# Splitting the adjacency load, reordering GpSimd's weight work, splitting a scan and adding matmuls of zeros in a four-layer kernel

**Profiler page.** One profiled execution on the slowest core, in us unless ns is written; L12 is line 12 of the kernel. 1 busy time (PEld: TensorE's weight loads), 2 busy tenths in 40 slices (PEclk: granted clock), 3 DMA queues, 4 the chain that ended last, 5 costly groups with the idle time before them and its releaser, 6 DMA issues.

```text
span 146.2 us, 2748 instructions; the slowest of 8 cores (143.0 to 146.2 us)
## 1 busy us (share of the span) xinstructions
PE 126.1 (86%) x1036; PEld 88.7 (61%) x1036; DVE 88.3 (60%) x258; ACT 56.7 (39%) x118; POOL 34.6 (24%) x73
## 2 busy tenths in 40 slices
PE   6793999999999699999698877879999988676893
PEld 1252968999677477647387354448875255555462
DVE  0382558989885972344789669770675885631322
ACT  4223502674856344611481110048034255059130
POOL 1070006695116500001770510150130000000010
PEclk9999559999999995559999999999999999999999
DMA  4999998100000000000000000000000000000000
GB/s 126 221 243 326 318 319 288 53 4 2 0 2 4 0 0 4 0 0 4 2 0 0 0 7 0 0 0 0 0 0 4 0 0 4 0 0 4 0 0 18
DMA packets 1573, 7.15 MB, mean 49 GB/s; under 512 B 171, under 2 KB 427, under 8 KB 1195
## 3 DMA queue, kind: packets, MB, share of 16 engines
q1 hardware_dynamic: 1417, 6.72, 15.7%
q10 hardware_dynamic: 144, 0.27, 0.6%
HBM read 6.92 MB, written 0.07 MB: 48 GB/s over the span
## 4 chain that ended last, share of the span: by engine, by line
PE 42%; issue 27%; DVE 15%; DMA 8%; POOL 4%; ACT 1%; SPq 1%; POOLq 0%
PE pp L306 36%; DMA early<-adj 8%; POOL rstd L958 3%; DVE xn L1125 3%; PE pp L369 2%; DVE col L1119 2%; PE pp L590 2%; PE pp L464 1%; DVE early L1119 1%; DVE X L1119 1%; DVE window L1119 1%; DVE st L1331 1%; DVE early L1481 1%; DVE nm L1409 1%; ACT early L805 1%
## 5 line engine op out<-in xcount | busy, mean ns | idle before, releaser
L958 POOL TENSOR_TENSOR rstd<-var,mhalf 128x2 f32<-128x2 f32 (+1 forms) x11 | 7.5, 683 | 80.5 <-DVE var L1125 80.5
L306 PE MATMUL pp<-zeros 128*128 128x512 bf16 x81 | 22.1, 401 | 1.5 <-POOL zeros L960 1.0
L791 ACT ACTIVATE hT<-pp,shf,scl 128x256 f32<-128x256 f32 (+1 forms) x11 | 6.1, 555 | 28.8 <-PE pp L464 28.8
L306 PEld LDWEIGHTS pp<-zeros 128*128 128x128 bf16 x81 | 8.0, 103 | 8.6 <-issue 1.9
L1526 DVE TENSOR_REDUCE nm<-pp 128x1 f32<-128x512 f32 x16 | 10.1, 683 | 2.1 <-PE pp L306 2.1
L939 ACT ACTIVATE window<-pp 128x512 f32<-128x512 f32 x16 | 8.3, 603 | 8.0 <-PE pp L306 8.0
L306 PE MATMUL pp<-hT,w_sb 128*128 128x256 f32 (+1 forms) x48 | 9.9, 353 | 0.0
L306 PEld LDWEIGHTS pp<-hT,w_sb 128*128 128x128 f32 x48 | 7.5, 190 | 2.3 <-ACT hT L791 1.8
L1119 DVE TENSOR_TENSOR X<-pp,Xb 128x256 f32<-128x256 f32 (+1 forms) x8 | 3.1, 390 | 8.8 <-PE pp L306 8.8
L464 PE MATMUL pp<-w_sb,xn 128*128 128x128 f32 x21 | 4.4, 287 | 4.5 <-DVE xn L1125 4.4
L865 ACT ACTIVATE gT<-pp,w_sb 128x256 f32<-128x256 f32 x16 | 7.1, 472 | 1.6 <-PE pp L306 1.6
(11 more groups left out here) (237 smaller groups left out, 266.3 us busy)
## 6 DMA issues: line engine op xcount, KB each, us to landing
wm_sb<-wm SPq DMA_DIRECT2D x1, 1290.0 KB, 14.2
w_sb<-w SPq DMA_DIRECT2D x1, 1068.5 KB, 21.3
early<-adj SPq DMA_DIRECT2D x1, 880.0 KB
rw_sb<-rows SPq DMA_DIRECT2D x1, 832.0 KB, 16.9
w_sb<-w SPq DMA_DIRECT2D x1, 798.5 KB, 18.8
w_sb<-w SPq DMA_DIRECT2D x1, 706.0 KB, 22.2
w_sb<-w SPq DMA_DIRECT2D x1, 531.5 KB, 6.3
xT<-xt ACTq DMA_DIRECT2D x1, 266.0 KB, 3.8
```

The source lines that it names most:

```text
L306: return pe.matmul(o, l, r, start=start, stop=stop)
L791: return act.activation(o, i, ACT.Identity, bias=bias, scale=scale)
L958: return pool.tensor_tensor(o, a, b, op)
```

**Starting point.**

- median of 3 runs: 148.48 us (147.26 to 148.54)
- profiled execution, its own time: 148.28 us
- its span on the slowest core (core 2): 146.2 us
- spans of the 8 cores: 143.0 to 146.2 us
- mean granted TensorE clock of the cores: 0.928 to 0.976
- TensorE matmul busy: 126.1 us (86%), 1036 instructions
- VectorE busy: 88.3 us (60%), 258
- ScalarE busy: 56.7 us (39%), 118
- GpSimd busy: 34.6 us (24%), 73
- first loads: wf, w0, adjacency, xT: 131.5, 531.5, 880.0, 266.0 KB

**Task.**

```python
# layer 0: graph attention, 16 heads, keys are the first 20 tokens
self_feat = concat([v, where(v.sum(-1) == 0, 0, q)]) @ W_self.T + b_self
for d in range(2):                      # adjacency and its transpose
    A = adj_f[:, :, :20, :]             # 11 labels, int32 in the input
    vb, mask = A @ w_bias + b_bias, A.sum(-1) > 0
    aff = where(mask, (qh @ kh.T) / sqrt(8), -9e15) + vb
    output += heads(softmax(aff) @ self_feat[:, :20], Wout[d]) + bout[d]
x = v + relu(output)
# layer 1: windows of 128 tokens, 8 heads, rotary embedding
x = x + g_msa * (attention(rmsnorm(x) * (1 + sc) + sh) @ W_out + b_out)
x = x + g_mlp * (gelu(h @ W_ff1 + b_ff1) @ W_ff2 + b_ff2)
# layer 2: a linear recurrence over the tokens (complex state of 32)
xs = associative_scan(x_t = Lam_bar * x_(t-1) + B_bar @ u_t)
x = x + gate_a * (2 * real(C @ xs) + D * u);  x = x + gate_ff * mlp(layernorm(x) ...)
# layer 3: attention over 512 tokens, 16 heads, and a gated mlp
x = x + mha(rmsnorm(x) ...);  x = x + ffn(rmsnorm(x) ...)
```

**Change tried.** Layer 0: the packed weights w0 and the adjacency are each loaded and (the adjacency) converted to float in two parts, the second parts after the first half of the adjacency. The self features are now finished on VectorE (the query's column, times "row is not zero", plus bias) in place of a rank-one matmul from a one-row tile; TensorE takes scores before labels, and values before the second labels; the second label group and the values have other banks. Three of the angle passes (steps times turn, rounded, subtracted) go from VectorE to GpSimd as four, and the subtraction of group 2's maxima goes from GpSimd to VectorE.

Later layers: GpSimd multiplies all gated weights and bias rows by their gates, and makes layer 1's residual sum, before the layer 1 attention, and waits with each later residual sum until the normalised tiles are written. Two groups of three matmuls of zeros stand in the layer 1 attention. The turn of B_bar comes between the two halves of the layer 1 mlp's last product. The scan is made in four pieces.

Left out of the diff below are hunks that only declare tiles. Blank lines and most unchanged lines are dropped.

```diff
@@ -279,8 +281,14 @@
...
         def _(sp):
-            for name, dst, src in (("wf", tiles["wf"][:, :], wf), ("w0", tiles["w0"][:, :], w0),
-                                   ("adj", adj.rearrange("r d c t -> r (d c t)"), adj_in), ("wm", tiles["wm"][:, :], wm),
+            adj_src = adj_in.rearrange("r (d c t) -> r (d c) t", d=2, c=2)
+            adj_dst = adj.rearrange("r d c t -> r (d c) t")
+            for name, dst, src in (("wf", tiles["wf"][:, :], wf),
+                                   ("w0", tiles["w0"][:, 0:W0_FIRST], w0[:, 0:W0_FIRST]),
+                                   ("adj0", adj_dst[:, :, half(0)], adj_src[:, :, half(0)]),
+                                   ("w0b", tiles["w0"][:, W0_FIRST:], w0[:, W0_FIRST:]),
+                                   ("adj1", adj_dst[:, :, half(1)], adj_src[:, :, half(1)]),
+                                   ("wm", tiles["wm"][:, :], wm),
                                    ("xtok", xtok.rearrange("p t f -> p (t f)"), xtok_in),
@@ -313,24 +321,20 @@
...
             eng.wait_ge(sem("consts"), 1)
-            keep_warm(4, 5)
+            keep_warm(4, 7)
             eng.wait_ge(sem("ld_xT"), 16)
...
                 n = xcols(b).stop - xcols(b).start
-                claim(eng, 6 + b, "keep", b + 1)
-                mm(bank(6 + b)[0:1, 0:n], ones[:, 0:1], xT[:, xcols(b)]).then_inc(sem("rowsum"), 1)
-            eng.wait_ge(sem("ld_wf"), 16)
-            claim(eng, 5, "qrow", 1)
-            mm(bank(5)[0:1, 0:P], W("cond"), W("wsq")).then_inc(sem("qrow_mm"), 1)
-            for b in range(G):
-                n = xcols(b).stop - xcols(b).start
-                claim(eng, b, "sfbT", b + 1)
-                mm(bank(b)[:, 0:n], W("wsv"), xT[:, xcols(b)], True, False)
-                eng.wait_ge(sem("keep"), b + 1)
-                eng.wait_ge(sem("qrow"), 1)
-                mm(bank(b)[:, 0:n], qrow[:, :], keep[:, xcols(b)], False, True).then_inc(sem("sf_mm"), 1)
+                claim(eng, 6 + b, "kq", b + 1)
+                mm(bank(6 + b)[:, 0:n], ones[:, :], xT[:, xcols(b)]).then_inc(sem("rowsum"), 1)
+                if b == 0:
+                    eng.wait_ge(sem("ld_wf"), 16)
+                    claim(eng, 5, "qcol", 1)
+                    mm(bank(5)[:, 0:1], W("wsq"), W("cond")).then_inc(sem("qcol_mm"), 1)
+                claim(eng, b, "sfT", b + 1)
+                mm(bank(b)[:, 0:n], W("wsv"), xT[:, xcols(b)]).then_inc(sem("sf_mm"), 1)
             def l0_queries(b):
@@ -342,9 +346,10 @@
...
                 eng.wait_ge(sem("kvrep"), 1)
-                claim(eng, 5 - d, "vraw", d + 1)
+                claim(eng, VALUE_BANK[d], "vraw", d + 1)
+                eng.wait_ge(sem("ld_w0b"), 16)
                 for c in range(NC0):
-                    last = mm(bank(5 - d)[0:RC, c * P:(c + 1) * P],
+                    last = mm(bank(VALUE_BANK[d])[0:RC, c * P:(c + 1) * P],
                               kvrep[:, HC * c:HC * c + HC, :].rearrange("p h m -> p (h m)"), W("wo")[:, tile_cols(d)])
@@ -385,13 +390,13 @@
             def l0_labels(b):
-                claim(eng, 5, "mtb", b + 1)
+                claim(eng, LABEL_BANK[b], "mtb", b + 1)
                 eng.wait_ge(sem("wlab"), 2)
                 for d in range(2):
-                    eng.wait_ge(sem(f"adj_f{d}"), 1)
+                    eng.wait_ge(sem(f"adj{b}_f{d}"), 1)
                     for t in range(NB):
                         for c in range(2):
-                            last = mm(bank(5)[:, (2 * t + d) * 2 * M0:(2 * t + d + 1) * 2 * M0],
+                            last = mm(bank(LABEL_BANK[b])[:, (2 * t + d) * 2 * M0:(2 * t + d + 1) * 2 * M0],
                                       adj_f[:, d, c, tile_cols(b * NB + t)], wlab[:, c, :, :].rearrange("r k m -> r (k m)"),
@@ -438,17 +443,17 @@
...
             l0_queries(1)
+            l0_scores(0)
             l0_labels(0)
-            l0_scores(0)
             l0_scores(1)
+            l0_values(0)
+            l0_values(1)
             l0_labels(1)
...
             l0_scores(3)
-            l0_values(0)
-            l0_values(1)
-            modulations(0)
             l0_turn(0)
             l0_turn(1)
+            modulations(0)
@@ -485,8 +490,12 @@
...
                 eng.wait_ge(sem("gated_w"), 2 + n)
-                for b in range(G):
-                    mlp_down(n, b)
+                mlp_down(n, 0)
+                if n == 0:
+                    claim(eng, 0, "bbT", 1)
+                    eng.wait_ge(sem("bbar"), 1)
+                    pe.transpose(bank(0)[:, 0:P], bbar[:, :], ident).then_inc(sem("bbar_tr"), 1)
+                mlp_down(n, 1)
             def l1_qkT(b):
@@ -609,7 +618,9 @@
...
                 l1_scores(0, r)
+            keep_warm(7, 3)
             l1_qkT(1)
+            keep_warm(0, 3)
             l1_keys(0, range(G3))
@@ -639,15 +650,12 @@
             mlp(0, W("wff1_1"))
-            claim(eng, 0, "bbT", 1)
-            eng.wait_ge(sem("bbar"), 1)
-            pe.transpose(bank(0)[:, 0:P], bbar[:, :], ident).then_inc(sem("bbar_tr"), 1)
-            eng.wait_ge(sem("bbT"), 1)
             keep_warm(1, 5)
...
                 claim(eng, 2 + b, "rotin", 2 * (b + 1))
+                eng.wait_ge(sem("bbT"), 1)
                 eng.wait_ge(sem("hT"), G * 2 + b + 1)
@@ -795,24 +803,24 @@
...
             act.activation(col[:, 2:3], col[:, 1:2], ACT.Exp).then_inc(sem("rho"), 1)
-            eng.wait_ge(sem("qrow_mm"), 1)
-            act.copy(qrow[:, :], bank(5)[0:1, 0:P]).then_inc(sem("qrow"), 1)
+            eng.wait_ge(sem("ld_w0"), 16)
             for b in range(G):
-                n = xcols(b).stop - xcols(b).start
-                eng.wait_ge(sem("sf_mm"), b + 1)
-                ident_act(sfT[:, xcols(b)], bank(b)[:, 0:n], W("bself")).then_inc(sem("sfT"), 1)
-            eng.wait_ge(sem("ld_adj"), 16)
-            act.copy(adj_f[:, 0, :, :], adj[:, 0, :, :]).then_inc(sem("adj_f0"), 1)
-            for n in range(2 * G):
-                b, d = n // 2, n % 2
-                eng.wait_ge(sem("ld_w0"), 16)
-                eng.wait_ge(sem("qh_mm"), n + 1)
-                ident_act(qhT[d][:, half(b)], bank(QH_BANK[n])[:, 0:TG], W("bq0")[:, d:d + 1]).then_inc(sem("qhT"), 1)
-            eng.wait_ge(sem("bsum"), 2)
+                for d in range(2):
+                    n = 2 * b + d
+                    eng.wait_ge(sem("qh_mm"), n + 1)
+                    ident_act(qhT[d][:, half(b)], bank(QH_BANK[n])[:, 0:TG], W("bq0")[:, d:d + 1]).then_inc(sem("qhT"), 1)
+                if b == 0:
+                    eng.wait_ge(sem("ld_adj0"), 16)
+                    act.copy(adj_f[:, 0, :, half(0)], adj[:, 0, :, half(0)]).then_inc(sem("adj0_f0"), 1)
+            eng.wait_ge(sem("bsum"), 1)
             for b in range(G):
-                ident_act(sfbT[:, half(b)], bank(b)[:, M0 if b == 0 else 0:][:, 0:TG], bsum[:, 1:2]).then_inc(sem("sfbT"), 1)
+                eng.wait_ge(sem("sfT"), b + 1)
+                ident_act(sfbT[:, half(b)], sfT[:, xhalf(b)], bsum[:, 0:1]).then_inc(sem("sfbT"), 1)
+            eng.wait_ge(sem("ld_adj1"), 16)
+            for d in range(2):
+                act.copy(adj_f[:, d, :, half(1)], adj[:, d, :, half(1)]).then_inc(sem(f"adj1_f{d}"), 1)
             def l0_exp(g):
-                eng.wait_ge(*((sem("sub0"), g + 1) if g < 3 else (sem("sub0_last"), 1)))
+                eng.wait_ge(*((sem("sub0"), g + 1) if g < G else (sem("sub0_last"), g - G + 1)))
                 act.activation(w0p[:, g, :, :], w0p[:, g, :, :], ACT.Exp).then_inc(sem("exp0"), 1)
@@ -823,13 +831,13 @@
...
                          PP[TURN0[g]][0:RLAST, :, 2 * P:3 * P]).then_inc(sem("w0T"), 1)
+            for d in range(2):
+                eng.wait_ge(sem("vf_mm"), d + 1)
+                act.copy(vraw[d], bank(VALUE_BANK[d])[0:RC, 0:NC0 * P]).then_inc(sem("vraw"), 1)
             l0_exp(0)
             l0_exp(1)
-            for d in range(2):
-                eng.wait_ge(sem("vf_mm"), d + 1)
-                act.copy(vraw[d], bank(5 - d)[0:RC, 0:NC0 * P]).then_inc(sem("vraw"), 1)
+            l0_evac(0)
             l0_exp(2)
-            l0_evac(0)
             l0_evac(1)
@@ -960,10 +968,8 @@
...
             pool.memset(mhalf[:, :], -0.5).then_inc(sem("consts"), 1)
+            pool.memset(rnd[:, :], ROUND)
             eng.wait_ge(sem("ld_w0"), 16)
-            tt(steps[:, :].rearrange("p (a c) -> p a c", c=16), W("steps_hi").unsqueeze(2).to_broadcast([P, T // 16, 16]),
-               W("steps_lo").unsqueeze(1).to_broadcast([P, T // 16, 16]), ALU.add).then_inc(sem("steps"), 1)
-
             lmask = W("lmask0")[0:LR, :].rearrange("r (c m) -> r c m", c=2)
@@ -971,6 +977,23 @@
...
                 .then_inc(sem("kvrep"), 1)
+            eng.wait_ge(sem("ld_w0b"), 16)
+            tt(steps[:, :].rearrange("p (a c) -> p a c", c=16), W("steps_hi").unsqueeze(2).to_broadcast([P, T // 16, 16]),
+               W("steps_lo").unsqueeze(1).to_broadcast([P, T // 16, 16]), ALU.add).then_inc(sem("steps"), 1)
```

(127 more changed lines are left out.)

**Outcome.** The edit saved 5.3% of the run time.

The changed kernel takes 141.39 us (median of 4 runs, 139.96 to 142.62) against 148.51 us for the kernel before on the same chip; the ratio is 0.947 with an interval of 0.935 to 0.959.

The account below looks back on a forecast made before the run. Three stretches were to decide: the front's wait for the adjacency and VectorE chain, the attention at TensorE's lower clock, and the scan. 148.48 - 3.0 - 0.9 - 0.6 = 144.0 us, range 141.3 to 146.6 us.

Parts of the forecast that it names:

- the front: Layer 0: adjacency lands earlier, scores before labels fill the wait, rank-one matmuls go, TensorE's work all shifts forward; 3.0 us less.
- TensorE's clock in the attention: Layer 1 attention: zeros in TensorE's waits may keep the clock up, saving 2 to 3 us; one in three, counted 0.9.
- the scan: Scan passes of 0.97 and 1.30 us split into four; gain limited by VectorE's queue to 0.6 us.
- GpSimd's new order: GpSimd's reordering takes weight products out of VectorE's busy stretches; counted as nothing.
- The landing of the first half of the adjacency: Front: 1,125 KB ahead instead of 1,809 KB, so it lands at about 10 us instead of 13.48, an estimate.
- The prediction's case for a slower kernel: GpSimd's angle passes delay its subtractions, front gain lost; with added matmuls and longer low clock, 150 us; slower by over 1% 0.04.
- the link from the waits to the fall: Attention: zeros where TensorE waits for VectorE's maxima might keep the clock up, shrinking some 10 us of half-speed matmuls.
- the two reasons: Scan: first piece runs while the second half is still multiplied; first output half leaves before the last pass; together 0.6 us.

**Why the prediction was wrong.**

The prediction took 4.5 us off: 3.0 for the front (the loads and the order of layer 0), 0.9 for TensorE's clock in the attention, 0.6 for the scan, and nothing for GpSimd's new order. The kernel took 141.39 us, 0.947 of the kernel before, which is 7.9 us less. The direction was right and the sum was too small, because a term of nearly 4 us was counted as nothing.

**GpSimd's order: counted as nothing, worth about 4 us; this is the main cause of the miss.** The prediction said that the reordering takes weight products out of VectorE's busy stretches and put no time on it, without a reason. In the kernel before, GpSimd started a product of 1.26 us or a sum right after the power of the variance that VectorE was waiting for, and so just ahead of VectorE's normalising write (of the tile `xn`) that the same power had released. VectorE's write then took 1.27 us instead of 0.28 and ended within 0.1 us of GpSimd's instruction. This happened in three places of every core (pairs of 1.69, 1.69 and 1.41 us in place of 0.48 to 0.60), with TensorE idle for 1.38, 1.11 and 0.90 us behind them on core 2. With GpSimd's new order and waits put alone into the kernel before, no such write was left, TensorE's idle time until these writes went from 4.4 to 1.0 us on each of two cores, three stretches shrank by 2.8, 0.8 and 0.2 us, and the kernel took 0.972 of the time (0.959 to 0.985), 4.1 us less. With the waits alone taken out of the changed kernel, stalled pairs of 1.41 us came back, and with them 1.5 us of the 3.8 by the traces.

The Trainium skill, "SBUF — State Buffer", section "SBUF: two separate sides", says that VectorE and GpSimd share one pair of SBUF ports as an exclusive lock. Of a GpSimd instruction and a VectorE instruction in a 2-port perf mode, or one with two SBUF inputs while GpSimd reads SBUF, the one that starts first keeps the pair for its whole length. No row names the mode of the `xn` write, but the trace agrees with the rule if it is such a mode: the write started at 71.19 us, 0.07 us after GpSimd's product (71.12), and 1.27 us later it ended within 0.1 us of the product's end at 72.38.

The rows needed for the term stood in the trace of the kernel before: the writes of `xn` have a mean of 401 ns and a median of 281, and the longest of these equal writes takes 1,274 ns.

**The front: forecast 3.0 us, 2.5 measured at layer 0's output on the median core.** The size was about right, the mechanism in part. The landing of the first half of the adjacency was put at about 10 us by its share of the bytes; that share gives 13.48 x 1,125 / 1,809 = 8.4 us, and ScalarE began to convert that half at 8.96 to 11.49 us, 10.8 on the median core. The first biased scores came 4.3 us earlier (14.66 us against 18.98 on the median core), and then 1.3 us were given back, so not all of it shifted forward as forecast. TensorE, busy for 4.00 of 4 us from 20 to 24 us on every core before, was busy for only 2.0 to 3.4 on seven of eight cores after. The prediction's case for a slower kernel had named one reason, GpSimd's angle passes in front of its subtractions: core 3 shows maxima ready at 17.13 us and subtracted at 19.75. With three of the four passes left out, 0.6 us of the 1.3 came back; the rest is open. A second loss hits single cores: on one core the second half of the adjacency was converted only at 17.23 us, TensorE stood still for 2.8 us and then worked at a clock of 0.52, and that core spent 21.5 us there instead of 16.2. With the front's part alone the kernel took 0.962 of the time (0.949 to 0.975), and layer 0's output came only 1.8 us earlier on the median core, since TensorE's clock fell in layer 0 on four of eight cores, while the slowest core ended 3.4 us earlier. Over all profiles layer 0's output comes at 31.3 us with the new front and its four angle passes (40 cores) and at 34.3 us with the old one (16 cores), which is the 3.0 us forecast. Why the ratio of the front alone is a gain of 5.6 us (3.7 to 7.6) and not 3 was not settled.

**The attention's clock: forecast 0.9 us as a one in three chance of 2 to 3 us, and not found.** The prediction held that zeros in TensorE's waits might keep the clock up. In the changed kernel the granted clock still fell in the attention on six of eight cores, to 0.50 to 0.59 over 4 us. Without the zeros the kernel took 0.942 of the time (0.932 to 0.952), no more than with them, and the stretch kept 17.95 us on the median core against 17.96. The step that failed is the link from the waits to the fall. In the kernel before, core 0 had TensorE busy for 2.74 of 4 us from 44 to 48 us and 4.00 of 4 from 48 to 52, and the clock fell in the next window. With the zeros the wait was gone, core 3 had TensorE busy for 8.00 of 8 us from 42 to 50 us at the full clock, and it fell to 0.60 over the next 4 us. What makes it fall was not shown.

**The scan: forecast 0.6 us, measured 0.4.** Of the two reasons one held. The first piece left the critical stretch, but the three pieces left in it take 1.54 + 0.75 = 2.29 us, no less than the two scans' 0.97 + 1.30 = 2.27. The first output half left early, and with it went VectorE's wait of 0.40 us for TensorE's output product, about all that was gained. With the scan whole again in the changed kernel that stretch was 4.79 us as before, against 4.36.

The stretches sum to 2.5 - 0.1 + 0.5 + 2.9 + 0.8 + 0.2 = 6.8 us less. The 0.5 us in the attention is the mix of cores that kept their clock, which no part of the change was shown to cause. The 6.8 us lie within the ratio's interval of 6.1 to 9.7 us; the rest to 7.9 us has no row.

**What to carry to other kernels.**

Look at the longest instruction of a group beside its median, not only at its mean: one tile's write that takes 1.27 us among writes of 0.28 is a wait that the profile counts as work. When GpSimd makes a small result that VectorE waits for, do not queue GpSimd's long SBUF work right behind it; do it in a stretch where VectorE is elsewhere, or let it wait until VectorE's write is done. Do not take an idle stretch somewhere ahead of a fall of TensorE's clock for its cause: here the waits were filled, TensorE was busy for 8.00 of 8 us, and the clock fell all the same.

**What was not expected of the hardware.**

VectorE's wait behind GpSimd shows as a longer VectorE instruction, not as idle time: 1.27 us instead of 0.28 for 128x128 f32, and even a product over a single column took 0.65 us instead of 0.16 while GpSimd's sum ran. VectorE's maxima over 128x640 took 0.82 us both with and without GpSimd's subtraction beside them, so not every instruction is held. TensorE's clock fell from 1.00 to 0.50 after 8.00 of 8 us in which the profile shows TensorE busy (core 3 of the changed kernel); in the attention it fell on most cores but not on all, with the same program and the same data shapes: from the first maximum to the first residual of the attention, cores of one execution took from 14.4 to 18.6 us.
